# Moving GpSimd's side work, gating the results sooner, and projecting the last batch's first blocks ahead, in a two-layer fused kernel

### What is the reference?

```python
xn = layernorm(x)
q = rope((xn @ Wqa @ Wqb).reshape(b, s, 16, 8))
k, v = split(xn @ Wkva @ Wkvb)          # 4 key heads, each for 4 query heads; k = rope(k)
w = softmax(where(causal, -inf, q @ k.T * 8 ** -0.5))
s = (w @ v) @ Wout + bout
z = xn * rsqrt(mean(xn * xn) + 1e-6) * rms_w
scores = softmax(z @ gate_w.T)           # 8 experts
ye = silu(z @ W1[e] + b1[e]) @ W2[e] + b2[e], e = argmax(scores)
x = x + s * silu(ye * max(scores))
```

### Which lines change?

- The steps of several GpSimd operations move: the last two of a batch's four list writes (18 and 21 to 17 and 18), the five root-mean-square operations (from step 22 to 31), with the rows for the experts on VectorE (33 to 36) and their store (36 to 38); a split of the rope results of one early batch (21 to 16).
- VectorE normalises batch 1 at step 19 in place of 23. ScalarE's first-part copy of late batches' keys moves from step 27 to 28.
- GpSimd writes the constants of the third stack buffer 23 steps earlier.
- The last expert tile is placed ten steps earlier, the tiles are spread over the shorter stretch, and the results' loads and tanh begin ten steps earlier in the last turn.
- The additions of the results to x in the last turn are VectorE's in place of GpSimd's.
- For the last batch, three of four row blocks of the attention output are transposed (step 35), copied and projected (step 38) in the last turn; behind it only the fourth is left. The store is split three to one in place of two to two.

```diff
-STATS_AT, RSTD_AT, NORM_AT = 7, 13, 23
-FINISH_AT, STATS2_AT, RSTD2_AT, RMS_AT, NORM2_AT, ROWS_AT, WRITE_ROWS_AT = 19, 20, 21, 22, 27, 33, 36
+STATS_AT, RSTD_AT, NORM_AT, FIRST_NORM_AT = 7, 13, 23, 19
+FINISH_AT, STATS2_AT, RSTD2_AT, RMS_AT, NORM2_AT, ROWS_AT, WRITE_ROWS_AT = 19, 20, 21, 31, 27, 36, 38
-CHOICE_STEPS, RANK_AT, PLACE_AT = (0, 1, 11, 12, 13, 14, 15, 16), 10, (14, 16, 18, 21)
+CHOICE_STEPS, RANK_AT, PLACE_AT = (0, 1, 11, 12, 13, 14, 15, 16), 10, (14, 16, 17, 18)
-SUM_AT, PART1B_AT, SPLIT_AT, STACK_AT = (10, 11), (11, 12), (12, 21), 17
+SUM_AT, PART1B_AT, SPLIT_AT, STACK_AT = (10, 11), (11, 12), {False: (12, 16), True: (12, 21)}, 17
-LATE_PART1B_AT, LATE_SPLIT_AT = {False: (26, 27), True: (34, 35)}, {False: (26, 29), True: (34, 36)}
+LATE_PART1B_AT, LATE_SPLIT_AT = {False: (26, 28), True: (34, 35)}, {False: (26, 29), True: (34, 36)}
-FIRST_TILE, LAST_TILE = STEPS + 2, STEPS * (B - 1) - 4
+EARLY_OT_AT, EARLY_S_AT = 35, 38
+FIRST_TILE, LAST_TILE = STEPS + 2, STEPS * (B - 1) - 14
-Y_AT, Y_TANH_AT = 11, 17
+Y_AT, Y_TANH_AT = 1, 7
...
+            def turn_early_o():
+                bank = take("oTe", B - 1, 0)
+                wait_for(pe, o_done, B - 1, NB - 2)
+                for i in range(NB - 1):
+                    last = pe.transpose(bank[:, P * i:P * i + P], o_rows[:, i], ident[:])
+                last.then_inc(made["oTe"].sem, 1)
+
+            def project_early():
+                bank = take("se", B - 1, 0)
+                pe.wait_ge(early_out, 2)
+                for i in range(NB - 1):
+                    last = pe.matmul(bank[:, P * i:P * i + P], oT[:, P * i:P * i + P], w_out, start=(i == 0),
+                                     stop=True, skip_group_check=True)
+                last.then_inc(made["se"].sem, 1)
...
             def copy_o(b):
                 bank = misc_wait(act, "oT", b, 0)
-                nc.scalar.copy(oT, bank).then_inc(oT_done.sem, 1)
+                if b < B - 1:
+                    nc.scalar.copy(oT, bank).then_inc(oT_done.sem, 1)
+                else:
+                    nc.scalar.copy(oT[:, P * (NB - 1):], bank[:, 0:P]).then_inc(oT_done.sem, 1)
...
-                    if step == NORM_AT:
+                    if step == (NORM_AT if t >= 0 else FIRST_NORM_AT):
                         normalise(t + 2)
...
+            def add(b):
+                wait_for(dve, gated_done, b, 0)
+                nc.vector.tensor_tensor(x_all[:, b], y_tanh[:, b], x_all[:, b], ALU.add).then_inc(result_done.sem, 1)
...
+            def finish_last(kind):
+
+                b = B - 1
+                early = kind == "se"
+                blocks = slice(0, NB - 1) if early else slice(NB - 1, NB)
+                bank = misc_wait(dve, kind, b, 0).rearrange("p (n d) -> p n d", n=NB)[:, blocks]
+                if early:
+                    dve.wait_ge(last_ready, 3)
+                nc.vector.tensor_tensor(y_tanh[:, b, blocks], bank, y_tanh[:, b, blocks], ALU.mult).then_inc(last_ready, 1)
+                dve.wait_ge(last_ready, 4 if early else 5)
+                nc.vector.tensor_tensor(x_all[:, b, blocks], x_all[:, b, blocks], y_tanh[:, b, blocks], ALU.add)\
+                    .then_inc(last_done, 1)
...
                 if t == B and step == 1:
                     combine(B - 1)
                     ready_last()
+                    finish_last("se")
...
-            def add(b):
-                wait_for(pool, gated_done, b, 0)
-                g.tensor_tensor(x_all[:, b], y_tanh[:, b], x_all[:, b], ALU.add).then_inc(result_done.sem, 1)
...
-                if step == 1 and 0 <= t + 2 < SBUFS:
+                if step == 1 and 0 <= t + 2 < SBUFS - 1:
                     second_consts(t + 2)
+                if step == 18 and t + 3 == SBUFS - 1:
+                    second_consts(SBUFS - 1)
```

More of the change, by code:

```diff
@@ L234, in projected @@
 def projected(t, step, early, late):
+    early = early[t + 2 == 0] if isinstance(early, dict) else early
     out = [(t + 2, early.index(step))] if 0 <= t + 2 < EARLY and step in early else []
@@ L260, in second_events @@
             out.append(("o", t, i))
+    if t == B - 1 and step == EARLY_OT_AT:
+        out.append(("oTe", t, 0))
+    if t == B - 1 and step == EARLY_S_AT:
+        out.append(("se", t, 0))
     for b, k in projected(t, step, Q_AT, LATE_Q_AT):
@@ L302, in wait_for, with __init__, after @@
     eng.wait_ge(count.sem, count.after(b, k))
+class Fixed:
+    def __init__(self, sem, value):
+        self.sem, self.value = sem, value
+    def after(self, b, k):
+        return self.value
 class Region:
@@ L570, in program @@
         oT_done = count("oT_done", 1)
+        early_out = sem("early_out")
+        made.update(oTe=Fixed(early_out, 1), se=Fixed(early_out, 3))
         s_done = count("s_done", 1)
@@ L596, in program @@
                    "wT": wT_done, "wc": wc_done, "q": rope_mult, "v": v_done, "m": minus2_done, "o": o_done,
-                   "oT": oT_done, "s": s_done, "tx": tileT_done, "th": pre_done, "ty": tile_done}
+                   "oT": oT_done, "s": s_done, "oTe": Fixed(early_out, 2), "se": Fixed(last_ready, 4), "tx": tileT_done, "th": pre_done, "ty": tile_done}
         def misc_bank_of(kind, b, k):
@@ L798, in _ @@
                     write_out(b)
-            half = NB // 2
-            for part in range(2):
+            for part, blocks in enumerate((slice(0, NB - 1), slice(NB - 1, NB))):
                 sp.wait_ge(last_done, part + 1)
-                sp.dma_start(out.rearrange("b (n p) d -> b p n d", p=P)[B - 1][:, half * part:half * (part + 1)],
-                             x_all[:, B - 1, half * part:half * (part + 1)]).then_inc(out_written, 16)
+                sp.dma_start(out.rearrange("b (n p) d -> b p n d", p=P)[B - 1][:, blocks], x_all[:, B - 1, blocks])\
+                    .then_inc(out_written, 16)
             sp.wait_ge(out_written, 16 * (B + 1))
@@ L1100, in turn_o @@
                 wait_for(pe, o_done, b, NB - 1)
-                turn_blocks("oT", b, 0, lambda i: o_rows[:, i])
+                if b < B - 1:
+                    turn_blocks("oT", b, 0, lambda i: o_rows[:, i])
+                else:
+                    bank = take("oT", b, 0)
+                    pe.transpose(bank[:, 0:P], o_rows[:, NB - 1], ident[:]).then_inc(made["oT"].sem, 1)
+            def turn_early_o():
[11 more added lines that the diff above has]
+                last.then_inc(made["se"].sem, 1)
             def project_out(b):
@@ L1107, in project_out @@
                     pe.wait_ge(experts_in, 12 * 16)
-                for i in range(NB):
-                    last = pe.matmul(bank[:, P * i:P * i + P], oT[:, P * i:P * i + P], w_out, start=(i == 0),
-                                     stop=True, skip_group_check=True)
+                for i in range(NB) if b < B - 1 else range(NB - 1, NB):
+                    last = pe.matmul(bank[:, P * i:P * i + P], oT[:, P * i:P * i + P], w_out,
+                                     start=(i == 0 or b == B - 1), stop=True, skip_group_check=True)
                 last.then_inc(made["s"].sem, 1)
@@ L1159, in second_step @@
                         turn_o(b)
+                    elif kind == "oTe":
+                        turn_early_o()
+                    elif kind == "se":
+                        project_early()
                     elif kind == "s":
@@ L1333, in copy_o, with copy_early_o @@
                 bank = misc_wait(act, "oT", b, 0)
-                nc.scalar.copy(oT, bank).then_inc(oT_done.sem, 1)
+                if b < B - 1:
+                    nc.scalar.copy(oT, bank).then_inc(oT_done.sem, 1)
+                else:
+                    nc.scalar.copy(oT[:, P * (NB - 1):], bank[:, 0:P]).then_inc(oT_done.sem, 1)
+            def copy_early_o():
+                act.wait_ge(early_out, 1)
+                wait_for(act, made["s"], B - 2, 0)
+                nc.scalar.copy(oT[:, 0:P * (NB - 1)], misc_bank_of("oTe", B - 1, 0)[:, 0:P * (NB - 1)])\
+                    .then_inc(early_out, 1)
             def second_step(t, step):
@@ L1345, in second_step @@
                         copy_o(b)
+                    elif kind == "oTe":
+                        copy_early_o()
                     elif kind == "tx":
@@ L1836, in second_step @@
                             times_s(b)
+                    for b in gates_at(step, 3):
+                        if b < B - 1:
+                            add(b)
                 if t == B and step == 1:
@@ L1857, in second_step @@
                     elif kind == "s":
-                        finish_last()
+                        finish_last("s")
                 for k in tiles_at(t, step, TM):
@@ L2141, in second_step @@
                     gather_tile(k)
[L2142 to L2145, removed]
                 (i, j), h = UNITS[step // KH], step % KH
```

### What did one profiled run look like?

How to read it: one execution, slowest core, us unless ns; L and a number is a source line. 1 busy time by engine, 2 the same in 40 slices (tenths; PEclk the granted TensorE clock), 3 DMA queues, 4 the chain that set the end, 5 groups by cost and what they waited for, 6 DMA issues and landing times.

```text
span 816.8 us, 16385 instructions
## 1 busy us (share of the span) xinstructions
PE 717.5 (88%) x5585; PEld 370.8 (45%) x5610; DVE 568.7 (70%) x1390; ACT 463.5 (57%) x935; POOL 488.8 (60%) x717
## 2 busy tenths in 40 slices
PE   3799999989898988888688999988999898999975
PEld 1334444535454544444342455545555455555411
DVE  5445757565656464667768889898788886788664
ACT  1577776757676766721145656555465554455682
POOL 3475657575858585934575648477485665264552
PEclk9799999999999999997559999999999999799975
DMA  3997777776767856302283333423323334223051
GB/s 99 121 157 92 92 91 90 94 91 82 88 92 58 112 87 82 42 22 29 62 237 62 92 93 110 114 102 113 113 106 89 132 99 130 78 74 127 4 159 48
DMA packets 73490, 76.83 MB, mean 94 GB/s; under 512 B 10473, under 2 KB 66146, under 8 KB 73408
## 3 DMA queue, kind: packets, MB, share of 16 engines
q1 hardware_dynamic: 68896, 70.75, 45.9%
q0 software_dynamic: 3552, 4.24, 1.9%
q10 hardware_dynamic: 960, 0.79, 0.7%
HBM read 13.37 MB, written 6.92 MB: 25 GB/s over the span
## 4 chain that ended last, share of the span: by engine, by line
PE 47%; POOL 18%; DVE 11%; issue 8%; SPq 6%; ACT 4%; DMA 3%; ACTq 1%; POOLq 0%; another core or an unknown queue 0%; DVEq 0%
PE av_er L844 7%; PE ring_mr_pv L1087 6%; POOL squares_experts L1926 5%; SPq L736 4%; PE ring_mr_pv L828 4%; DVE ffn_stack L1722 4%; PE ring_mr_pv L1046 3%; PE av_er L1068 3%; POOL token_list L1973 3%; PE misc L1136 3%; PE misc L1128 3%; PE misc L897 3%; PE misc L889 2%; PE misc L872 2%; ACT q_stack_probs L1317 2%
## 5 line engine op out<-in xcount | busy, mean ns | idle before, releaser
L1317 ACT ACTIVATE q_stack_probs<-av_er 128x512 f32<-128x512 f32 x320 | 174.1, 596 | 138.1 <-PE av_er L1068 137.7
L1722 DVE TENSOR_REDUCE ffn_stack<-ring_mr_pv 128x1 f32<-128x512 f32 (+3 forms) x352 | 205.5, 632 | 13.8 <-PE ring_mr_pv L1046 11.8
L1185 ACT ACTIVATE squares_experts<-ring_mr_pv 128x512 f32<-128x512 f32 x320 | 177.4, 604 | 39.0 <-PE ring_mr_pv L828 34.3
L1926 POOL TENSOR_SCALAR_AFFINE_SELECT squares_experts<-squares_experts 128x640 f32<-128x640 f32 (+2 forms) x192 | 91.2, 508 | 99.3 <-ACT squares_experts L1185 98.3
L2087 POOL TENSOR_SCALAR_AFFINE_SELECT q_stack_probs<-q_stack_probs 128x512 f32<-128x512 f32 x128 | 82.5, 666 | 97.7 <-ACT q_stack_probs L1317 97.3
L828 PE MATMUL ring_mr_pv<-q_stack_probs,k_stack_tiles 96*128 96x512 bf16 (+3 forms) x512 | 109.9, 305 | 0.7 <-DMA k_stack_tiles<-parts_rows 0.7
L844 PE MATMUL av_er<-squares_experts,v_ones_stack 128*32 128x512 f32 (+3 forms) x1024 | 96.1, 447 | 13.3 <-POOL squares_experts L1926 13.3
L1042 PE MATMUL ring_mr_pv<-mask,ident_b 64*128 64x64 bf16 (+2 forms) x704 | 86.8, 212 | 10.4 <-DVE ffn_stack L1722 9.6
L828 PEld LDWEIGHTS ring_mr_pv<-q_stack_probs,k_stack_tiles 96*128 96x128 bf16 x512 | 45.6, 101 | 63.4 <-issue 29.3
L2129 POOL DMA_INDIRECT expert_out<-sg_tile_out,gate_route x39 | 42.5, 1090 | 26.3 <-DVE sg_tile_out L1777 19.5
L1456 DVE COPY av_sb<-av_er 128x512 f32<-128x512 f32 x32 | 22.0, 687 | 50.7 <-PE av_er L844 48.6
(11 more groups left out here) (229 smaller groups left out, 1428.6 us busy)
## 6 DMA issues: line engine op xcount, KB each, us to landing
k_stack_tiles<-squares_experts SPq DMA_DIRECT2D x39, 578.0 KB
q_stack_probs<-parts_rows SPq DMA_DIRECT2D x90, 128.0 KB, 4.6
k_stack_tiles<-parts_rows SPq DMA_DIRECT2D x90, 128.0 KB, 7.1
prep_project<-prep_project SPq DMA_DIRECT2D x36, 64.0 KB
ffn_stack<-prep_project SPq DMA_DIRECT2D x36, 64.0 KB
x_all<-L_attn_hidden_states SPq DMA_DIRECT2D x8, 256.0 KB, 7.7
rows<-sg_tile_out SPq DMA_DIRECT2D x8, 256.0 KB, 4.0
squares_experts<-L_ffn_W SPq DMA_DIRECT2D x1, 2048.0 KB, 8.0
```

Of the source, the lines that this page charges most:

```text
L1185: nc.scalar.activation(squares[:, c % 2, slot], ring[:, n % RING], ACT.Square)\
L1317: nc.scalar.activation(probs[:, u % 2, group_at(n)].rearrange("p h q -> p (h q)"), er[:, n % ER], ACT.Exp, scale=EXP_SCALE).then_inc(exp_d ...
L1722: nc.vector.tensor_reduce(maxima[:, i, h0:h0 + heads], mr[:, (MB * b + n) % MR, 0:heads * keys].rearrange("p (h k) -> p h k", h=heads), AX ...
L1926: g.affine_select(out=view, in_=view, compare_op=ALU.is_ge, fill=0.0, base=0, pattern=pattern, channel_multiplier=-1).then_inc(masked1.sem, 1)
```

### How fast was the old version?

| | us |
|---|---|
| median of 3 executions | 822.35 |
| range | 818.61 to 822.76 |
| the profiled execution, own time | 818.56 |
| its span in the profile | 816.8 |
| TensorE busy in the span | 717.5 (88%) |
| VectorE busy | 568.7 (70%) |
| GpSimd busy | 488.8 (60%) |
| ScalarE busy | 463.5 (57%) |

### What happened to the run time?

The edit hardly moved the run time (+0.43%).

The changed kernel took 822.86 us (median of 20 executions, 816.06 to 828.93), the kernel before 819.62 us (20 executions, 814.81 to 822.76). The ratio is 1.0043, 95% interval 1.0024 to 1.0061: a little slower. Times are medians, while each ratio with its interval is taken over the fast executions, so it can differ by about 0.15% from the quotient of the medians. The forecast was 808 us.

The account below looks back on a forecast made before the run. The prediction took TensorE, about 94% busy in the first half, to be held back mostly by GpSimd's masking (13.3 us of waits); 7 + 3 + 3 + 2 - 1 = 14 us less than 822.35 gave about 808 us, 8 in 10 between 797 and 818.

Parts of the forecast that it names:

- 7 us less in the first layer: First layer: five norm operations leave GpSimd's chain before the mask; six or seven turns give back 1 us or more each.
- 3 at the changeover and the start: Between the halves: third-buffer fills done a turn earlier free about 2 us; earlier normalisation at the start perhaps 1 us.
- 3 in the last turn: Last turn: GpSimd adds of 1.67 us leave the chain; on VectorE about 0.7 us each in idle time; 3 us less.
- 2 at the end: Behind the last attention sum: one block left of four saves 3.8 us; early projection's added work leaves net 2 us.
- 1 us more for the tighter tiles: 39 expert tiles packed ten steps tighter: TensorE work enters full turns, fetches a crowded SyncE queue; costs perhaps 1 us.
- its route to the other side: Moved norm operations meet next turn's masks, delaying rows and expert choice; tiles wait for weights; 828 us, slower 0.06.
- The other half of that route: Tighter tiles wait for weights behind the stack copies; with the norm-operation half, a microsecond or two a turn.
- the 2 us that were forecast: Changeover: three fills of 0.2 to 0.95 us for the third buffer, done a turn earlier, free about 2 us.
- The earlier normalisation: Start of the kernel: normalising earlier saves perhaps 1 us.
- The mechanism of the end: Behind the last attention sum, 5.4 us of transposes, copy, projection and VectorE operations become about 1.6 us with one block left.

### Why was the prediction wrong?

The forecast of 808 us was a sum: 7 us less in the first layer, 3 at the changeover and the start, 3 in the last turn and 2 at the end, and 1 us more for the tighter tiles. The main cause of the outcome is two parts of the change that cost more than was forecast and together ate what the rest saves: the list writes packed at steps 14 to 18, priced at nothing, and the expert tiles packed ten steps tighter. The changed kernel with both put back took 813.34 us for 823.61 of the kernel before, ratio 0.9881, so the rest gains 1.2%.

The cost of the list writes is shown both ways. On the kernel before, they alone cost 0.61% (824.56 for 820.68 us), and put back alone in the changed kernel they gave back 0.83% (ratio 1.0043 to 0.9960). The cost of the tiles is shown on the kernel before (1.04%, 831.12 for 823.61 us) and in the changed kernel once the list writes are back (0.9960 to 0.9881), but not with them packed (see the end of this section). The product 0.9881 x 1.0061 x 1.0104, 1.0045, meets the measured 1.0043 in part by luck, since with only the tiles put back the costs did not add.

The stages, from one trace each in us, show where the time went. Stalls of all engines, 2 to 4 us each, fall into the first layer of every trace, so differences of 2 or 3 us there prove nothing by themselves.

| stage | forecast | before | changed | list writes back | tiles back | both back | both and norm operations back |
|---|---|---|---|---|---|---|---|
| start, to ScalarE's second copy of v | -1 | 75.7 | 74.9 | 75.0 | 74.9 | 74.8 | 77.5 |
| first layer, to its eighth copy of v | -7 | 248.7 | 254.0 | 249.4 | 257.9 | 250.7 | 251.3 |
| changeover, to its first copy in the second layer | -2 | 103.7 | 102.2 | 101.5 | 100.6 | 102.0 | 97.3 |
| second layer, to its last row-maximum copy | +1 | 336.8 | 340.6 | 340.5 | 337.5 | 334.9 | 337.0 |
| last turn and end | -5 | 51.9 | 50.9 | 48.0 | 49.6 | 48.4 | 49.8 |

- **First layer, forecast 7 us less: the step that failed.** The prediction counted the five norm operations (about 1.8 us) taken out of GpSimd's chain, 1 us a turn, and left out that in the same stage the fourth list write moves from behind a mask to ahead of it, 0.96 us and 0.30 us of idle time. In the turn from 115 us TensorE's waits for masks went from 0.67 and 0.51 us to one of 1.93 us. With the list writes moved alone, the mask waits keep their sum (12.9 for 13.3 us), but single ones of 1.75 to 1.90 us were followed at times by a granted clock of 0.50, and low-clock time (at 0.50) from 40 to 360 us rose from 3.4 to 13.7 us. In the whole change it is 13.6 us. So the stage became 5.3 us longer and not 7 shorter. The gain itself was also forecast too large: with the list writes in their old place the last three of six turns are 0.8 to 0.9 us shorter with the norm operations moved (40.0 for 40.9 us), 2.6 us in all, and the first three are not.
- **What the moved norm operations cost later was foreseen only as a risk.** The prediction had it only as its route to the other side, that they delay the rows. That happens once, in the last batch: the last of the five (0.20 us) stands behind a split that waits 6.57 us for ScalarE, and TensorE then waits 7.09 us. With the operations at their old steps the longest such wait is 1.5 us, and the changeover takes 97.3 for 102.0 us. Net, the ratio with the move is 0.9881 and without it 0.9913, with intervals that overlap, so no gain of the move is shown. The other half of that route, tighter tiles that wait for weights behind the stack copies, did happen, as told below.
- **Changeover and start, forecast 3 us less: right for the constants, and its largest term was left out.** With tiles, lists and norm operations all put back, the kernel is still 0.87% faster than before (813.56 for 820.68 us), and its changeover is 6.4 us shorter. The constants done a turn earlier took TensorE's wait on a mask in the first turn of the second layer from 2.80 to 0.15 us there, near the 2 us that were forecast. More came from the split of one early batch's rope results that moved from step 21 to 16, which the forecast did not price. Before, it stood on GpSimd behind a norm operation that waited 5.57 us for VectorE, and VectorE's row maxima and TensorE waited for it:

```profile
386.44 0.24 POOL L1931 TENSOR_SCALAR var_eps<-mean_var 128x4 f32<-128x4 f32 x1 [5.57 <-DVE mean_var L1490]
391.09 1.14 POOL L2080 TENSOR_TENSOR prep_project<-prep_project 32x512 bf16<-32x512 f32 x1
392.33 1.38 DVE L1713 TENSOR_TENSOR prep_project<-misc,rope_k_sb 32x512 f32<-32x512 f32 x2 [5.07 <-POOL prep_project L2080]
394.35 0.28 PE L1042 MATMUL ring_mr_pv<-mask,ident_b 64*128 64x64 bf16 x2 [6.64 <-DVE ffn_stack L1722]
```

  With the split ahead of that operation the same wait of TensorE is 1.47 us. In the changed kernel the 7.09 us wait of the moved norm operations takes most of this back, and the changeover is only 1.5 us shorter. No run moved the split or the constants alone. The earlier normalisation gave under 1 us: the second batch's copy of v came at 74.9 us for 75.7.
- **Last turn, forecast 3 us less, and the end, 2 us less.** The mechanism of the end was right: with one block left, the last product on TensorE is 0.77 us for 2.05 us. But VectorE's silu, scaling and early result of the last batch now run from 811.45 to 816.09 us, ahead of the copy of the last attention sums, and TensorE waits 3.79 us for that copy, where before it waited 0.91 us. From the last row-maximum copy of ScalarE to the end of the span is 50.9 us, for 51.9 us before: together about 1 us in place of 5. With tiles and lists back that stretch is 48.4 us, so 3.5 us of the 5 were there, and in the changed kernel they did not show. What the additions on VectorE are worth by themselves was not tested; between 790 and 810 us TensorE's waits in the trace are for ScalarE's exp (0.68 to 1.00 us each), not for GpSimd.
- **Tighter tiles, forecast 1 us more: mis-sized.** With the results' loads and tanh, which moved along, they cost 1.04% alone, about 8 us. The weights are fetched by SyncE in the order of its program, behind runs of stack copies of 0.7 us each; with less room between tiles TensorE waits 8.9 us in place of 2.9 for them. Low clock in the second layer was 20.5 us for 10.2, but only 6.8 us of it followed such waits. The same waiting appears in the changed kernel as 9.8 us, and goes when the tiles go back (2.2 us). The Trainium skill, "DMA: Bandwidth & Descriptors", section "Anatomy of one DMA", says that a semaphore wait of a DMA is done by the issuing sequencer before dispatch; the section is on transfers that GpSimd issues. The rows of SyncE, which issues the fetch only after the copies, fit it but do not test it.

The Trainium skill, "TensorE: Matmul & The Clock Gate", section "What's actually happening", says that the clock gate's timing varies from one execution to the next. The traces agree in so far as a wait of 1.76 us at 216 us of the changed kernel was followed by clock 0.50, while the same wait at 215 us with only the tiles put back, whose first layer is the same, was not; within the changed kernel one of the same length at 258 us was not either.

One thing stays open. Putting only the tiles back, with the list writes still packed, gave 1.0053 (1.0022 to 1.0084), where the product of the other factors gives 0.994. The waits for weights were down to 2.2 us in its trace, and the second layer was 3 us shorter. That trace has a second stall of all engines in the first layer, near 306 us, and that turn took 45.9 for 41.8 us; whether such stalls are more frequent in this kernel's other executions, and so explain the median, was not tried.

### What carries over to other kernels?

In a program whose engines issue in order, moving an operation earlier is a cost to whatever it passes: price a move by the wait it lands in front of, on every engine and in the last batch as well as in the middle ones. Two short waits put together can cost more than both apart, since the clock may fall after the longer one (as it did here after 5 of 12 waits of 1.75 to 1.93 us). When a change has many parts, test the ones believed cheap first; here the two that were thought worth 1 us or nothing carried the loss.

### What did the runs show of the hardware?

- Single idle times of TensorE of only 1.75 to 1.93 us were followed by 2 to 4 us at half clock in 5 of 12 cases (three traces with the packed list writes); those of 0.48 to 0.68 us in the same place never were.
- Indirect DMAs issued one after the other on GpSimd are 0.96 to 0.98 us each with 0.30 us idle between, so a fourth one costs about 1.27 us of GpSimd's time.
- All eight traces have at least one stretch in the first layer in which TensorE, VectorE and ScalarE stand still together for 2 to 4 us, released by nothing that the profile shows: seven near 180 us, the kernel with the list writes moved alone near 304 us, and the one with only the tiles put back near 180 and 306 us. What it is stays open.
